# Top-p graph kernel: small weights loaded ahead, row sums and adjacency remainders moved to TensorE

## Chip, cores and metric

The kernel runs on one core of a Trainium2 chip. The metric is the device time of one execution in microseconds (us); the kernel before takes 906.29 us (median of three runs). TensorE (PE) multiplies matrices into PSUM, VectorE (DVE) and ScalarE (ACT) do elementwise work, GpSimd (POOL) and SyncE (SP) mostly issue transfers here. PSUM has eight banks of 128 x 512 f32.

## What is computed

2048 nodes with 128 features pass four layers, each added to its input: a masked attention over the adjacency, a mixture of 16 experts (two per node), a graph layer with top-p attention, and a second expert layer. The change touches the passage from the second layer to the third.

```python
x = x + gnn0(layernorm(x), adj)
x = x + experts(layernorm(x))              # two experts' rows per node are summed
X = layernorm(x)                           # enters the third layer:
R = adj + eye(N);  R = R / R.sum(-1)
for n in range(2):
    A = top_p(softmax((X @ W1.T @ W2.T) @ (X @ W3.T).T))   # rows cut at 0.9 of their mass
    Xf = R @ Xf;  Xa = A @ Xa
    Z = Z + Xf @ U1[n].T + Xa @ U2[n].T
x = x + layernorm(X + Z) * g + b
x = x + second_experts(layernorm(x))
```

## The kernel before

All instructions are written out engine by engine in program order; semaphores order the engines among each other, and `nc.Block()` ends with a meeting of all engines. The first block holds the first two layers, the second block the other two.

**End of the first block.** 31 expert blocks of 256 rows pass PE, ACT and DVE; POOL scatters each result to `ys_scratch` in memory (L365, two indirect transfers per block). SP waits until all have landed (L307) and loads them back, two rows per node, in eight transfers (L311) into `yg`. DVE adds both rows and `res` for each of four chunks of 512 nodes (L609, L610) and takes the statistics (L115).

**Start of the second block.** SP loads the small weights `W1`, `W2`, `W3`, `U1`, `U2` (L1096 to L1101); PE transposes them and ACT copies them out (L1888 to L1894, L1692 to L1700). Meanwhile DVE makes mean and inverse deviation (L133 to L139, L121 to L125) and normalises 16 tiles of 128 nodes into `h` (L1221). PE transposes `h` (L1908, `turn_x`), DVE and ACT copy the result to `xnT`, and PE makes the keys and queries (L1913 `make_kk`, L1917 `make_qq`).

**The groups.** Rows are handled in eight groups g of two tiles s. In the first of the two steps a tile's logits (L1928) go to banks 0 to 3, DVE takes the row maximum (L1273 to L1277, `row_max`), ACT takes the exponential (L1730, `exp`), and only then may PE write the next tile's logits. `group(0, g)` on DVE finds the threshold, takes the next tile's row maximum, makes the two masks (L1498), raises flags, takes the row maximum after that, reads the flags that PE has summed (L2030, L1526 to L1533) and lets PE turn the masks (L2003).

**The product with the adjacency.** `make_ab(q)` (L1972) makes, for a chunk q of four tiles, two products of `xnT` with `U1`: one stays in f32 (`hacc`, L1766), the other is split into three bf16 parts that PE multiplies with the bf16 adjacency. ACT copies the first part (L1768), DVE subtracts it (L1252, `rest`), ACT copies the second part (L1773, `second`), DVE subtracts again (L1259, `third`). `rx_first(0)` (L1935, 96 products) needs all of them, and in group 0 DVE takes its result (`take_w(0)`, L1362) after the row maximum of tile (0,1,1) and before it reads the flags. POOL adds the identity to the 16 diagonal blocks of the adjacency (L1137) before that.

## Time and profile before

| What | us |
|---|---|
| median of three runs (906.08 to 907.62) | 906.29 |
| the profiled execution | 908.57 |
| its span | 906.6 |
| busy in the span: PE / DVE / ACT / POOL | 721.8 / 677.7 / 475.4 / 221.7 |
| last scatter issued, first load of `ys_scratch` issued | 298.62, 301.02 |
| first logits of the top-p steps | 331.73 |
| group 1 of the first step begins on DVE | 368.70 |

Busy time is a sum over stages with different limits. The stage that the change touches lies between 298 us and 377 us, about a twelfth of the span; after it the eight groups, the second step and the last layer follow without change. Between the span and the execution's own time lie 2.0 us.

### The profile page before, as it was taken

How to read it: one execution, taken by the hardware profiler on the slowest of the kernel's cores; microseconds unless marked ns; L12 is line 12 of the kernel's file. 1: busy time of each engine (PE TensorE's matmuls, PEld its weight loads, DVE VectorE, ACT ScalarE, POOL GpSimd, SP SyncE). 2: the span in 40 equal slices, each digit the busy share in tenths (PEclk: the TensorE clock that was granted, in tenths of full speed). 3: DMA queues.
4: the chain of work that ended last, by engine and by line, in shares of the span. 5: the costliest groups of instructions: out<-in, count | busy, mean ns of one | idle time of the engine just before them, and what ended most of it. 6: DMA issues, size and time to landing. Idle time of an engine off the chain costs nothing.

```text
span 906.6 us, 15368 instructions
## 1 busy us (share of the span) xinstructions
PE 721.8 (80%) x5089; PEld 532.6 (59%) x5091; DVE 677.7 (75%) x2322; ACT 475.4 (52%) x699; POOL 221.7 (24%) x477
## 2 busy tenths in 40 slices
PE   4999999689999077799999786967769788775294
PEld 2455555448998045567778485755437576675153
DVE  6658678724444458889872879999799999996768
ACT  4777686215555034466563563749587586602141
POOL 3401330334666250000000132143151341500000
PEclk9999999689999579999999998879798897798588
DMA  8664000065886300000000000000000003001001
GB/s 160 101 97 73 25 22 4 25 199 166 234 234 182 110 19 1 0 2 1 1 1 2 0 3 1 2 1 1 1 1 1 2 2 94 1 1 31 0 1 46
DMA packets 50436, 41.91 MB, mean 46 GB/s; under 512 B 7376, under 2 KB 48208, under 8 KB 50352
## 3 DMA queue, kind: packets, MB, share of 16 engines
q1 hardware_dynamic: 33136, 21.00, 8.3%
q0 software_dynamic: 11456, 14.62, 7.7%
q10 hardware_dynamic: 5760, 5.27, 2.4%
q8 instruction: 40, 0.66, 0.3%
q14 instruction: 44, 0.36, 0.1%
HBM read 39.69 MB, written 9.57 MB: 54 GB/s over the span
## 4 chain that ended last, share of the span: by engine, by line
DVE 39%; PE 16%; issue 4%; ACT 3%; DVEq 1%; SPq 0%; DMA 0%; POOLq 0%; POOL 0%; ACTq 0%
DVE big L1498 6%; PE bank L1928 4%; DVE cand L1412 4%; DVE rm L1267 3%; PE bank L2020 3%; PE bank L2003 3%; DVE cand L1273 3%; DVE hacc L1407 2%; DVE cand L1432 2%; DVE big L1487 2%; DVE top L1427 2%; DVE big L1484 2%; PE bank L1935 2%; ACT big L1760 1%; PE bank L2184 1%
## 5 line engine op out<-in xcount | busy, mean ns | idle before, releaser
L2003 PE MATMUL bank<-ident,big 128*128 128x128 f32 x512 | 81.5, 310 | 35.2 <-DVEq L1533 26.3
L1760 ACT ACTIVATE big<-bank 128x512 f32<-128x512 f32 x128 | 70.7, 597 | 73.4 <-PE bank L2003 73.3
L2003 PEld LDWEIGHTS bank<-ident,big 128*128 128x128 f32 x512 | 62.9, 157 | 62.4 <-DVEq L1533 27.4
L1935 PE MATMUL bank<-parts,adjT 128*128 128x128 bf16 x1536 | 93.3, 225 | 7.8 <-DVE parts L1259 4.3
L1935 PEld LDWEIGHTS bank<-parts,adjT 128*128 128x128 bf16 x1536 | 91.6, 101 | 10.5 <-issue 6.6
L1928 PE MATMUL bank<-kk,qq 64*128 64x512 f32 x256 | 78.0, 736 | 15.7 <-ACT big L1730 15.6
L1730 ACT ACTIVATE big<-bank,negm 128x2048 f32<-128x2048 f32 x32 | 62.7, 1958 | 50.0 <-DVE fsc L1537 39.9
L1498 DVE SCALAR_TENSOR_TENSOR big<-big,st 128x2048 f32<-128x2048 f32 x32 | 73.9, 2347 | 4.9 <-PE bank L2003 4.9
L365 POOL DMA_INDIRECT ys_scratch<-big,parts x62 | 59.9, 967 | 47.4 <-ACT big L720 37.3
L794 PE MATMUL bank<-big,xn 128*128 128x512 f32 x128 | 62.2, 608 | 5.7 <-DVE big L512 5.7
L778 PE MATMUL bank<-xnT 128*128 128x512 f32 x128 | 62.6, 614 | 2.3 <-DVE xnT L501 2.3
L2020 PEld LDWEIGHTS bank<-xa,big 128*128 128x128 f32 x512 | 58.2, 192 | 4.9 <-issue 4.9
L2020 PE MATMUL bank<-xn,big 128*128 128x128 f32 x512 | 60.3, 276 | 0.0
L931 PE MATMUL bank<-big 128*128 128x256 f32 x248 | 60.1, 386 | 0.0
L2020 PE MATMUL bank<-xa,big 128*128 128x128 f32 x512 | 60.1, 277 | 0.0
L2020 PEld LDWEIGHTS bank<-xn,big 128*128 128x128 f32 x512 | 58.3, 192 | 0.3
L600 DVE TENSOR_TENSOR big<-big,bank 128x512 f32<-128x512 f32 x31 | 21.3, 688 | 46.1 <-ACT big L738 46.1
L512 DVE TENSOR_TENSOR big<-big,adjT 128x1024 f32<-128x1024 f32 x32 | 40.6, 1271 | 19.4 <-ACT big L670 17.3
L359 POOL DMA_INDIRECT xs_scratch<-xa,parts x32 | 35.5, 1109 | 73.3 <-DVE parts L494 64.7
L1928 PEld LDWEIGHTS bank<-kk,qq 64*128 64x128 f32 x256 | 26.3, 221 | 43.7 <-issue 21.6
L931 PEld LDWEIGHTS bank<-big 128*128 128x128 f32 x248 | 45.8, 195 | 5.3
L628 ACT ACTIVATE adjT<-bank 128x1024 bf16<-128x1024 bf16 x32 | 32.5, 1016 | 24.4 <-PE bank L765 24.4
(355 smaller groups left out, 1477.8 us busy)
## 6 DMA issues: line engine op xcount, KB each, us to landing
big<-in_L_ffn_w_dram SPq DMA_DIRECT2D x93, 128.0 KB
big<-in_adj_dram POOLq DMA_DIRECT2D x8, 512.0 KB, 7.4
big<-xs_scratch ACTq DMA_DIRECT2D x31, 132.0 KB
kk<-in_adj_dram POOLq DMA_DIRECT2D x4, 512.0 KB, 8.1
qq<-in_adj_dram POOLq DMA_DIRECT2D x4, 512.0 KB, 10.0
big<-ys_scratch SPq DMA_DIRECT2D x8, 256.0 KB, 4.9
xs_scratch<-hacc SPq DMA_DIRECT2D x9, 132.0 KB
xs_scratch<-hacc ACTq DMA_DIRECT2D x8, 132.0 KB
```

What stands on the lines that cost most here:

```text
L365: pool.indirect_dma_start(ys_dram, bass.IndirectOffsetOnAxis(dest[:, m, a:a + 1], 0), yb[:, m % NB, a, :], None).then_inc(b_st[m % NB], 16)
L512: nc.vector.tensor_tensor(two(pm[:, q % 4, :]), two(e2[:, q % EB, :]), pair_of(p, c), ALU.mult).then_inc(pm_ready, 1)
L778: mm = nc.tensor.matmul(bank[:, 2 * (q % 2) + k, :], xnT[:, jt * P:(jt + 1) * P], xnT[:, c * CH:(c + 1) * CH], start=True, stop=True)
L794: mm = nc.tensor.matmul(bank[:, 4 + c % 2, :], xn[:, jt, :], pm[:, q % 4, k * CH:(k + 1) * CH], start=(jt == 0), stop=(jt == NT - 1))
L931: mm = nc.tensor.matmul(bank[:, b + m % 2, c * SB:(c + 1) * SB], w[:, m % NB, c * P:(c + 1) * P], xsT[:, m % 2, :], start=True, stop=True)
L1498: v = op(nc.vector.scalar_tensor_tensor(out=mk[:, s, :], in0=src[:, s, :], scalar=S1(V_, s), in1=src[:, s, :], op0=ALU.is_ge, op1=ALU.mult ...
L1730: nc.scalar.activation(prob[:, b, s, :], bank[:, 0:4, :].rearrange("p b n -> p (b n)"), ACT.Exp, bias=negm[:, b, s:s + 1], accum_out=Z[:, ...
L1760: nc.scalar.activation(MT[:, 4 * q:4 * q + 4, s * P:(s + 1) * P], bank[:, 5 + q % 2, :].rearrange("p (j i) -> p j i", j=4), ACT.Copy).then ...
L1928: nc.tensor.matmul(bank[:, c, :], qq[lo:lo + DA, (g * G + s) * P:(g * G + s + 1) * P], kk[lo:lo + DA, c * CH:(c + 1) * CH], start=True, st ...
L1935: mm = nc.tensor.matmul(bank[:, b, i * P:(i + 1) * P], adjT[:, jt, t * P:(t + 1) * P], parts[:, k, jt, :], start=(jt == 0 and k == 0), sto ...
L2003: mm = nc.tensor.transpose(bank[:, 5 + q % 2, j * P:(j + 1) * P], mk[:, s, jt * P:(jt + 1) * P], ident[:, :])
L2020: mm = nc.tensor.matmul(bank[:, 7, s * P:(s + 1) * P], MT[:, jt, s * P:(s + 1) * P], src[:, jt, :], start=(jt == 0), stop=(jt == NT - 1))
```

## The change

- The small weights and `ln_b`, `ln_g` are loaded by SP at the end of the first block, into a part of `big` that is free there, and turned by PE and copied by ACT at the end of that block. POOL's 16 additions of the identity move there too, ahead of its scatters.
- The loads of `ys_scratch` move behind the meeting of the engines, four on SP's queue and four on ACT's.
- The sum of the two rows and `res` is made on PE: three 128 x 512 products with the identity accumulate in a bank per chunk, ACT copies the bank to `res`, and DVE takes the statistics from there.
- Half of the 16 tiles are normalised by DVE, half by ACT.
- `rest` and `third` leave DVE. PE forms the remainders in PSUM: it makes the second product once more (`less_ab`: four products with `U1`, then one or two products with minus the identity, `negb`), and ACT copies the second and the third part from there.
- The order on PE and ACT in group 0 is written anew.

PE at the passage between the blocks, before: the weights' transposes and product (L1888 to L1894) stand behind the block's end (the two branches).

```order
L931 MATMUL bank<-big 128x256 x4
L916 MATMUL bank<-big 128x128 x8
L273 UNCONDITIONAL_BRANCH
L1885 UNCONDITIONAL_BRANCH
L1888 MATMUL bank<-ident,big 128x64
L1889 MATMUL bank<-ident,big 64x64
L1891 MATMUL bank<-ident,big 128x128 x4
L1894 MATMUL bank<-big 128x64
L1908 MATMUL bank<-ident,xn 128x128 x16
```

After, they stand ahead of it, and the twelve sums (L1895) ahead of the transposes of `h` (L1911):

```order
L971 MATMUL bank<-ident,big 128x128 x4
L974 MATMUL bank<-big 128x64
L285 UNCONDITIONAL_BRANCH
L1889 UNCONDITIONAL_BRANCH
L1895 MATMUL bank<-big,ident 128x512 x2
L1895 MATMUL bank<-res,ident 128x512
L1895 MATMUL bank<-big,ident 128x512 x2
L1895 MATMUL bank<-res,ident 128x512
L1895 MATMUL bank<-big,ident 128x512 x2
L1895 MATMUL bank<-res,ident 128x512
L1895 MATMUL bank<-big,ident 128x512 x2
L1895 MATMUL bank<-res,ident 128x512
```

The weights' work now precedes the meeting, and PE has the sums to do before it can turn anything.

PE in group 0, before, from the products with `U1` (L1972) to the turning of the masks (L2003); L1928 are logits, L1935 is `rx_first(0)`, L2030 the sum of the flags:

```order
L1972 MATMUL bank<-UT,xnT 128x256 x8
L1928 MATMUL bank<-kk,qq 128x512 x4
L1972 MATMUL bank<-UT,xnT 128x256 x8
L1928 MATMUL bank<-kk,qq 128x512 x4
L1935 MATMUL bank<-parts,adjT 128x128 x96
L1928 MATMUL bank<-kk,qq 128x512 x4
L2030 MATMUL bank<-fl,ones 1x4
L2003 MATMUL bank<-ident,big 128x128 x8
```

After, the last part of the same stretch; L1931 are the logits of tile (0,1,1), L1992 and L1995 the remainders, L2052 the flags, L1938 `rx_first(0)`:

```order
L1980 MATMUL bank<-UT,xnT 128x256 x8
L1992 MATMUL bank<-UT,xnT 128x128 x4
L1995 MATMUL bank<-parts,negb 128x512
L1992 MATMUL bank<-UT,xnT 128x128 x4
L1995 MATMUL bank<-parts,negb 128x512
L1931 MATMUL bank<-kk,qq 128x512 x4
L1992 MATMUL bank<-UT,xnT 128x128 x4
L1995 MATMUL bank<-parts,negb 128x512 x2
L1992 MATMUL bank<-UT,xnT 128x128 x4
L1995 MATMUL bank<-parts,negb 128x512 x2
L2052 MATMUL bank<-fl,ones 1x4
L1938 MATMUL bank<-parts,adjT 128x128 x96
```

`rx_first(0)` moves from ahead of the last logits of group 0 to behind them and behind the sum of the flags, and eight remainders stand among the logits.

ACT in group 0, after, from the exponential of tile (0,0,1) (L1722, L1724) to that of (0,1,0) and on to (0,1,1); L1760 and L1762 copy the products of a chunk, L1767 is `second`, L1771 `third`:

```order
L1722 ACTIVATE cand<-cand,negm 128x64
L1724 ACTIVATE big,Z<-bank,negm 128x2048
L1760 ACTIVATE hacc<-bank 128x512
L1762 ACTIVATE parts<-bank 128x512
L1767 ACTIVATE parts<-bank 128x512 x2
L1771 ACTIVATE parts<-bank 128x512 x2
L1760 ACTIVATE hacc<-bank 128x512
L1762 ACTIVATE parts<-bank 128x512
L1760 ACTIVATE hacc<-bank 128x512
L1762 ACTIVATE parts<-bank 128x512
L1722 ACTIVATE cand<-cand,negm 128x64
L1724 ACTIVATE big,Z<-bank,negm 128x2048
```

The copies of chunk 1 have moved behind the exponential of (0,0,1), and the copies of chunks 2 and 3, which stood ahead of `second`, follow two copies each of `second` and `third`.

The diff, cut to its core (the moved weights' code reads the same in its new place):

```diff
 # first block, SP
-                for k in range(NB):
-                    sp.wait_ge(b_st[k], 32 * ((MB - 1 - k) // NB + 1))
-                for c in range(NC):
-                    for k in range(2):
-                        rows = ys_dram[k * N + c * CH:k * N + (c + 1) * CH, :].rearrange("(t p) d -> p t d", p=P)
-                        sp.dma_start(yg[:, k, c * TPC:(c + 1) * TPC, :], rows).then_inc(b_got[c], 16)
+                sp.dma_start(raw[0:DA, :], L1_gnn_W3).then_inc(c_ld, 16)
...
 # first block, DVE
-                for c in range(NC):
-                    dve.wait_ge(b_got[c], 32)
-                    ts = slice(c * TPC, (c + 1) * TPC)
-                    ch.link(nc.vector.tensor_tensor(yg[:, 0, ts, :], yg[:, 0, ts, :], yg[:, 1, ts, :], ALU.add))
-                    nc.vector.tensor_tensor(res[:, ts, :], res[:, ts, :], yg[:, 0, ts, :], ALU.add).then_inc(b_x, 1)
...
 # second block, DVE
+                for c in range(NC):
+                    dve.wait_ge(b_x, c + 1)
+                    tile_stats(ch, res, range(c * TPC, (c + 1) * TPC))
...
-                for t in range(NT):
-                    nc.vector.tensor_scalar(h[:, t, :], res[:, t, :], mean[:, t:t + 1], rstd[:, t:t + 1], ALU.subtract,
-                                            ALU.mult).then_inc(c_xn, 1)
+                nc.vector.scalar_tensor_tensor(out=nmr[:, :], in0=mean[:, :], scalar=-1.0, in1=rstd[:, :],
+                                               op0=ALU.mult, op1=ALU.mult).then_inc(c_xn, 1)
+                for c in range(NC):
+                    for t in range(c * TPC, c * TPC + 2):
+                        nc.vector.tensor_scalar(h[:, t, :], res[:, t, :], mean[:, t:t + 1], rstd[:, t:t + 1],
+                                                ALU.subtract, ALU.mult).then_inc(c_xn, 1)
...
 # second block, ACT
+                load_y(act, 1)
+                for c in range(NC):
+                    act.wait_ge(c_sum, c + 1)
+                    nc.scalar.activation(chunk_of(resflat, c), bank[:, 4 + c, :], ACT.Copy).then_inc(b_x, 1)
+                act.wait_ge(c_xn, 1)
+                for c in range(NC):
+                    for t in range(c * TPC + 2, (c + 1) * TPC):
+                        nc.scalar.activation(h[:, t, :], res[:, t, :], ACT.Identity, bias=nmr[:, t:t + 1],
+                                             scale=rstd[:, t:t + 1]).then_inc(c_xn_a, 1)
...
                 exp(0, 0, 0)
+                take_qq(0, 3)
                 take_ab(0)
+                exp(0, 0, 1)
                 take_ab(1)
-                second(0)
-                exp(0, 0, 1)
+                for q in range(2):
+                    second(q)
+                for q in range(2):
+                    third(q)
                 take_ab(2)
-                second(1)
                 take_ab(3)
-                second(2)
-                second(3)
...
 # second block, PE
+                for c in range(NC):
+                    pe.wait_ge(b_got[c], 32)
+                    ts = slice(c * TPC, (c + 1) * TPC)
+                    for k, v in enumerate((yg[:, 0, ts, :], yg[:, 1, ts, :], res[:, ts, :])):
+                        mm = nc.tensor.matmul(bank[:, 4 + c, :], ident[:, :], v.rearrange("p t d -> p (t d)"),
+                                              start=(k == 0), stop=(k == 2))
+                    mm.then_inc(c_sum, 1)
...
+                def less_ab(q, j):
+                    b = 4 + j + 2 * (q % 2)
+                    if j:
+                        pe.wait_ge(ab_mid, q + 1)
+                    else:
+                        pe.wait_ge(ab_part, 2 * q + 2)
+                    for i in range(TPC):
+                        nc.tensor.matmul(bank[:, b, i * P:(i + 1) * P], tile_of(xnT, q * TPC + i), UT[:, 1, :],
+                                         start=(i == 0), stop=False)
+                    for k in range(j + 1):
+                        mm = nc.tensor.matmul(bank[:, b, :], negb[:, :], flat_parts(k, q), start=False, stop=(k == j))
+                    mm.then_inc(ab_last if j else ab_rest, 1)
...
                 make_ab(0)
+                logits(0, 0, 1)
                 make_ab(1)
-                logits(0, 0, 1)
+                for q in range(2):
+                    less_ab(q, 0)
+                logits(0, 1, 0)
+                for q in range(2):
+                    less_ab(q, 1)
                 make_ab(2)
                 make_ab(3)
-                logits(0, 1, 0)
+                for q in range(2, NC):
+                    less_ab(q, 0)
+                logits(0, 1, 1)
+                for q in range(2, NC):
+                    less_ab(q, 1)
+                pe.wait_ge(ab_fin, NC)
+                flag_sum(0)
                 rx_first(0)
-                logits(0, 1, 1)
-                flag_sum(0)
```

## Rows read from the trace of the kernel before

**Rows 1.** Timeline: start us, us, engine, line, operation, count [idle before, releaser]; end of block one
```profile
286.32 0.38 SPq L292 DMA_DIRECT2D big<-in_L_ffn_w_dram  x1
...
298.62 0.97 POOL L365 DMA_INDIRECT ys_scratch<-big,parts  x1 [0.30 <-issue]
301.02 5.12 SPq L311 DMA_DIRECT2D big<-ys_scratch  x8
304.81 0.69 DVE L609 TENSOR_TENSOR big<-big 128x512 f32<-128x512 f32 x1 [10.64 <-DMA big<-ys_scratch]
...
307.78 0.69 DVE L609 TENSOR_TENSOR big<-big 128x512 f32<-128x512 f32 x1 [0.64 <-DMA big<-ys_scratch]
...
313.68 0.87 DVE L115 BATCH_NORM_STATS2 stats<-res 128x6 f32<-128x128 f32 x4
```
**Rows 2.** Timeline, start of block two up to the first logits
```profile
315.06 1.28 ACT L1690 ACT_TABLE_LOAD   x1 [19.01 <-PEq L273]
...
315.09 0.19 DVE L133 TENSOR_TENSOR mean<-stats 128x16 f32<-128x16 f32 x1 [0.54 <-PEq L273]
...
318.48 4.19 DVE L1221 TENSOR_SCALAR xn<-res,mean,rstd 128x128 f32<-128x128 f32 x16
...
321.58 0.37 PE L1888 MATMUL bank<-ident,big 64*128 64x64 f32 x1 [26.20 <-DMA big<-in_L_gnn_U_dram]
...
323.65 3.67 PE L1908 MATMUL bank<-ident,xn 128*128 128x128 f32 x16
...
329.06 2.74 PE L1913 MATMUL bank<-xnT,small 128*128 128x512 f32 x6
...
331.73 1.99 PE L1928 MATMUL bank<-kk,qq 64*128 64x512 f32 x8
```
**Rows 3.** Windows: stretch, length, busy PE, PEld, DVE, ACT, POOL, PEclk, DMA, GB/s
```profile
298.00:300.00 2.00, 0.00 (x0) 0.00 (x0) 0.00 (x0) 0.00 (x0) 1.29 (x2) 0.50 0.08 33
...
326.00:328.00 2.00, 2.00 (x9) 1.64 (x8) 0.85 (x2) 0.85 (x2) 2.00 (x7) 0.61 0.00 0
...
358.00:359.00 1.00, 1.00 (x18) 1.00 (x17) 1.00 (x1) 1.00 (x2) 0.00 (x0) 0.86 0.00 0
```
**Rows 4.** Groups by line and form on ACT: busy us, mean ns, idle before
```profile
L637 ACT ACTIVATE xa<-res,nmr,rstd 128x128 f32<-128x128 f32 x16 | 6.6, 482 | 2.2 <-DVE nmr L432 2.2
...
L1768 ACT ACTIVATE parts<-bank 128x512 bf16<-128x512 f32 x4 | 2.4, 598 | 0.0
```
**Rows 5.** Timeline, prices on PE from other places; f32 products have two records each
```profile
185.74 10.52 PE L890 MATMUL bank<-adjT,onesb 128*1 128x512 bf16 x48
...
520.65 1.16 PE L2118 MATMUL bank<-UT,xnT 128*128 128x128 f32 x8 [1.98 <-DVE xn L1567]
...
530.64 5.53 PE L1935 MATMUL bank<-parts,adjT 128*128 128x128 bf16 x96
```
**Rows 6.** Timeline, POOL's first scatter of expert results and its additions of the identity
```profile
212.39 0.97 POOL L365 DMA_INDIRECT ys_scratch<-big,parts  x1 [20.12 <-ACT big L720]
...
323.71 6.19 POOL L1137 TENSOR_TENSOR adjT<-adjT,identb 128x128 bf16<-128x128 bf16 x16 [7.61 <-DMA lng<-in_L_gnn_ln_g_dram]
```
**Rows 7.** Timeline, group 0 of the first step
```profile
337.18 3.72 PE L1972 MATMUL bank<-UT,xnT 128*128 128x256 f32 x16 [0.69 <-ACT qq L1713]
...
345.48 1.95 ACT L1730 ACTIVATE big<-bank,negm 128x2048 f32<-128x2048 f32 x1
...
346.46 1.99 PE L1972 MATMUL bank<-UT,xnT 128*128 128x256 f32 x8 [1.72 <-DVE big L1252]
...
354.68 7.15 PE L1935 MATMUL bank<-parts,adjT 128*128 128x128 bf16 x96 [4.30 <-DVE parts L1259]
...
366.08 0.61 DVE L1362 SCALAR_TENSOR_TENSOR hacc<-bank,rinv,hacc 128x128 f32<-128x128 f32 x2
...
368.70 0.35 DVE L1427 MAX8 top<-cand 128x8 f32<-128x64 f32 x2
```
**Rows 8.** Timeline, group 1: its first mask and what it waited for
```profile
376.90 2.35 DVE L1498 SCALAR_TENSOR_TENSOR big<-big,st 128x2048 f32<-128x2048 f32 x1 [1.45 <-PE bank L2003]
```

More of the change, by code:

```diff
@@ L265, in build @@
             "t_done", "t_out", "h_done", "sil_done", "g_ready", "d_done", "y_out", "x_done"))
+        DA = L1_gnn_W1.shape[0]
+        STEPS = L1_gnn_U1.shape[0]
+        raws = big[:, 8192:8192 + 3 * P + 2 * STEPS * D]
+        raw, raw1, raw2 = (raws[:, k * P:(k + 1) * P] for k in range(3))
+        rawU = raws[:, 3 * P:].rearrange("p (k d) -> p k d", k=2 * STEPS)
+        wkk = small
+        wqq = sb("wqq", [P, 2 * DA])
+        UT = sb("UT", [P, 2 * STEPS, D])
+        lng = sb("lng", [P, D])
+        negb = sb("negb", [P, P], BF16)
+        c_ld, c_ldg, c_wt, c_wt_out, c_id = (sem("c_" + v) for v in ("ld", "ldg", "wt", "wt_out", "id"))
         def pair_of(jp, c):
@@ L360, in _ @@
                                                     xg[:, t % (2 * TPC), :], None).then_inc(scattered[c % 2], 16)
+                nc.gpsimd.memset(negb[:, :], 0.0)
+                pool.drain()
+                nc.gpsimd.affine_select(out=negb[:, :], in_=negb[:, :], compare_op=ALU.not_equal, fill=-1.0, base=0,
+                                        pattern=[[-1, P]], channel_multiplier=1).then_inc(c_id, 1)
+                pool.wait_ge(rsum_done, NC)
+                for t in range(NT):
+                    d = adjT[:, t, t * P:(t + 1) * P]
+                    nc.gpsimd.tensor_tensor(d, d, identb[:, :], ALU.add).then_inc(c_id, 1)
                 for m in range(MB):
@@ L1450, in group @@
                     vV = op(nc.vector.tensor_reduce(S(V_), TV, AX_X, ALU.min))
-                    if n == 0 and g == 0:
-                        third(1)
-                        for q in range(2, NC):
-                            rest(q)
-                            third(q)
                     if n == 0 and g + 1 < NG:
@@ L1540, in _ @@
                 take_qq(0, 2)
-                rest(0)
                 row_max(0, 0, 1)
-                third(0)
-                rest(1)
                 for g in range(NG):
@@ L1817, in _ @@
                         exp(0, g + 1, 0)
+                    if g == 0:
+                        for q in range(2, NC):
+                            second(q)
+                        for q in range(2, NC):
+                            third(q)
+                    if g + 1 < NG:
                         exp(0, g + 1, 1)
```

153 lines of the change are left out of this document (64 added, 89 removed).

## Prediction, made before the changed kernel was timed

> **What bounds the kernel now.** I read the page's busy shares first, then the timeline from the last scatter to the second group, then the windows for the clock. At the passage nothing is computed between the last scatter's issue (298.62) and 304.81, when the first pair of loads has landed [rows 1]. VectorE then sums, takes statistics until 314.55, makes the deviations (315.09 to 318.48) and normalises until 322.67 [rows 1, 2]. PE cannot turn the finished tiles before its small weights, which land at 321.58; their work ends at 323.65, the transposes at 327.32, and the first logits begin at 331.73 [rows 2]. In group 0 VectorE is the bound: it makes the remainders with ACT in between, PE waits 4.30 for the last of them before the 96 products [rows 7], and group 1 begins at 368.70, 36.97 after the first logits. What counts is therefore when the first logits begin, how long the stretch from there to group 1 becomes, and one wait in group 1 [rows 8]. All later stages follow DVE in order and are shifted by the sum.
>
> **Edits that cost nothing.** The weights' nine transfers go to SP's queue behind the last expert load (286.32) and have until 301.02, when SP issued its next one [rows 1]; in their old place the issues and the landing took from about 315 to 321.58. PE and ACT do the weights' work behind the last block: ACT is free 19.01 before 315.06, at 296.05, and its table load of 1.28 and four short copies [rows 2] end near 299.2. POOL is busy to 299.59 and the load of the results waits for the landing at 301.02 [rows 1], so they are covered; without this cover the table load and copies would cost some 2.5. POOL's 16 additions (6.19) move ahead of its expert scatters, where it was idle for 20.12 [rows 6]; the weights they need are long final. SP and ACT issue four loads each instead of eight from SP (5.12). ACT has nothing else to do there, and what follows waits for PE.
>
> **First part of the sum: the entry.** DVE's sums (0.69 and 0.69 a chunk, beside 0.87 for statistics) leave. PE gets twelve f32 products of 128 x 512. Three of these take 2.74 [rows 2], so twelve take 10.9 at the full clock of 2.4 GHz. But PE has been idle, and the granted clock in 298 to 300 is 0.50, that is 1.2 GHz [rows 3]. When PE began at 321.58 after its long idle, the clock rose inside the window 326 to 328 (mean 0.61, so near 327.6): 6.0 after the work began; after 354.68 it rose inside 358 to 359 (mean 0.86, near 358.3), 3.6 after [rows 2, 3, 7]. Work at half speed for 3.6 to 6.0 loses 1.8 to 3.0. From 304.8 the sums end at 317.5 to 318.7; I take 318.0, the middle. Then ACT's copy (0.6), the last statistics (0.87), the deviations (3.4) and one short operation for the bias (0.2): 323.1. ACT normalises eight tiles at 0.41 each (6.6 for 16) [rows 4], 3.3 in all, while DVE does the other eight in 2.1: the last tile is ready at 326.4. PE follows chunk by chunk, and its last four transposes (a quarter of 3.67) end at 327.3, against 327.32 before. So the two gains of the passage, weights ahead and normalisation halved, are eaten by sums that are later than VectorE's. PE is idle again from 318.0 to about 323.9, so keys and queries again start at half clock; it comes back 3.6 to 6.0 later, at 327.5 to 329.9, against 327.6. That is -0.1 to +1.1. With the sums' 0.6 to either side, the first logits move by -0.8 to +1.9; I take **+0.3**, near the row at 327.6.
>
> A rule of the Trainium skill speaks against one half of this. ScalarE: Activation LUTs, section Rules for kernel authors, gives add and multiply to VectorE rather than ScalarE. Here the tile costs 0.41 on ACT and 0.26 on DVE, which agrees in direction; but left to DVE alone the 16 tiles would take 4.2 and the entry would end about 0.9 later. By rows the split is the better choice, and the sum goes by them.
>
> **Second part: from the first logits to group 1.** DVE loses eight passes of about 0.69 and the waits between them, but the order on PE and ACT has a new chain. I count from the first logits. The exponential of tile (0,0,1) began 13.75 after them [rows 7]; one `make_ab` (1.86, half of 3.72) fewer lies ahead, so it begins at 11.7 and with its accumulator read ends at 13.8. Only then ACT copies chunk 1 (two copies of 0.6, which overlap a little, 1.1) [rows 4]: 14.9. PE makes the first remainder of chunk 1, four products with `U1` (1.16) and one bf16 product (10.52 / 48 = 0.22) [rows 5], less the overlap of the ends, 1.25: 16.2. Logits (0,1,0), 1.95: 18.1. Two second remainders of 1.4: 20.9. Two `make_ab`: 24.7. ACT's copies of chunk 3: 25.8. The exponential of (0,1,0), 2.4 with its short one ahead and the accumulator's read, queued behind these copies on ACT: 28.2. Logits (0,1,1), 1.95: 30.1. VectorE, whose masks are done by then, waits for these logits, so its saved passes buy nothing. Two more second remainders, 2.8: 32.9. The last third part, 0.6: 33.5, and the flags, 0.2. Now `rx_first(0)`: 7.15 before, with the clock down at its start, 5.53 at full clock elsewhere [rows 5, 7]. PE has been busy up to it, so I take 5.5: 39.2. DVE may take its result only then, and from that operation to group 1 passed 2.6 (366.08 to 368.70). Group 1 begins 41.8 after the first logits instead of 36.97: **+4.9**. Before, the 96 products ran under VectorE's row maximum and masks; that cover is gone.
>
> The clock has two more places. PE waits from about 12 to 14.9, for chunk 1's copies. After an idle time of 1.72 ahead of 346.46 the clock stayed at full, after 4.30 ahead of 354.68 it fell [rows 3, 7]; 2.9 lies between. If it falls, 1.8 to 3.0 are lost on the chain. Bounds 0 and 3.0; I take **+1.5**. In group 1 the first mask waited 1.45 for turned masks [rows 8], and PE was then at half clock after an idle time; now PE is idle there only 2.6. Bounds -1.45 and 0; I take **-0.4**.
>
> **Sum.** 0.3 + 4.9 + 1.5 - 0.4 = +6.3. Against the profiled execution's own 908.57 that is 914.9; against the median of 906.29, which is 2.3 lower, it is 912.6. The lower bound is -0.8 + 4.9 - 1.45 = +2.65, or 908.9; the upper 1.9 + 4.9 + 3.0 = +9.8, or 916.1.
>
> **Rivals.** (A) Not slower: TensorE keeps its full clock through the passage. It decides at the first sum: if the clock is 1.00 there and stays, the sums end at 315.7, the last tile is ready at 324.1, the last transposes end at 324.6 and keys and queries take 4.4 as before, so the logits begin at 329.0, 2.7 earlier; group 0 gives +4.9, the dip is gone and group 1 returns 1.45: +0.75, 907.0, with some 3.5 to either side from the unshown costs (903.5 to 910.5). For it: PE turns the weights at 295 to 299, which shortens the idle time. Against it: the window 298 to 300 stands at 0.50 three us after the last product [rows 3], and the loads cannot come before 304.8.
>
> (B) The late clock everywhere: 6.0 after each start and a dip in group 0, the upper bound, with a further 1 us if the 96 products, too, begin at half clock (7.15): 917.
>
> (C) The sums stay at half clock all the way, 21.8 instead of 13.2: 8.6 more, 921. The Trainium skill, TensorE: Matmul & The Clock Gate, section Loop structure matters more than you think, marks a loop that waits for a transfer ahead of its products as one in which TensorE runs cold. The rows bear this out for the first product only: a pair of loads lands within 3.0 of the one before (304.81, 307.78) [rows 1], while a chunk's three products take 5.5 at half clock, so after the first chunk PE finds its data there and works without a break.
>
> **How the numbers follow.** My forecast, the chain in group 0 with the entry about level, gets 0.78, A 0.14, B 0.05, C 0.03. Predicted is the forecast's 912.6. The range, 908.4 to 916.0, is the forecast's own with its bounds; it takes in the upper end of A and leaves out the rest, B's end and C, together under 0.2. A measurement of this kernel can tell 0.2% (1.8 us) from no change. Faster than 904.5 is the low end of A: 0.04. Within 0.2% is the middle of A: 0.08. Slower is all else: 0.88.
>
> **What would show it.** In the new profile: weights' products near 295 to 299 on PE and no wait for them; `big` loads at the same 301 to 306; sums with a clock of 0.50 for the first 3.6 to 6.0 and an end near 318; the last transposes of `h` near 327 and the first logits within 2 of 332; the row maximum of (0,1,1) some 29 after these logits, with VectorE idle ahead of it; `rx_first(0)` behind the flags' sum, begun about 33.7 after, and VectorE idle for about 6 ahead of `take_w(0)`, with PE as its releaser; group 1 about 42 to 43 after the first logits. From group 1 on, each group takes as long as before. The prediction is wrong if the sums run at full clock from the start, if the logits begin before 330, or if `take_w(0)` does not wait for the 96 products.

## The result, and the profile after

The changed kernel takes 916.23 us (median of 10 runs, 912.49 to 921.17), the kernel before 906.91 on the same chips: a ratio of 1.0105, with a 95% interval of 1.008 to 1.0131. The profiled execution took 916.17, with a span of 914.4 against 906.6. The direction was forecast; the size, +6.3, was too small by 3.0, measured between the medians (+9.3). The two profiled executions that the table compares lie 7.6 apart, since the one before was 1.7 above its median.

| us | before | after | difference | forecast |
|---|---|---|---|---|
| first load of the results issued | 301.02 | 304.87 | +3.85 | 0 |
| first sum (before: on DVE) | 304.81 | 309.47 | +4.66 | 0 |
| first logits | 331.73 | 336.46 | +4.73 | +0.3 |
| first mask of group 1, counted from there | 45.17 | 51.08 | +5.91 | +6.0 |
| end of the span | 906.6 | 914.4 | +7.8 | +6.3 |

At the first mask of group 1 the kernel is 10.6 late (376.90 [rows 8] and 387.54); 2.8 come back by the end of the span, nearly all in the second step.

**The passage between the blocks.** The timeline of the changed kernel, selected rows with the same columns as [rows 1]; L392 is POOL's scatter, L1106 the loads, L1895 the sums (first and last rows), L1691 the copy to `res`, L1911 the transposes of `h`, L1931 the logits:

```profile
298.10 0.97 POOL L392 DMA_INDIRECT ys_scratch<-big,parts  x1 [0.30 <-issue]
298.18 0.28 ACT L771 ACTIVATE wqq<-bank 128x128 f32<-128x128 f32 x1
304.74 0.10 POOL L1146 MEMSET first<- 128x1 f32 x1 [5.67 <-POOLq L285]
304.87 2.08 SPq L1106 DMA_DIRECT2D big<-ys_scratch  x4
304.88 2.18 ACTq L1106 DMA_DIRECT2D big<-ys_scratch  x4
309.47 3.78 PE L1895 MATMUL bank<-big,ident 128*128 128x512 f32 x4 [11.33 <-DMA big<-ys_scratch]
...
321.74 1.02 PE L1895 MATMUL bank<-res,ident 128*128 128x512 f32 x2
322.80 0.60 ACT L1691 ACTIVATE res<-bank 128x512 f32<-128x512 f32 x1 [1.98 <-PE bank L1895]
...
327.51 2.13 DVE L1242 TENSOR_SCALAR xn<-res,mean,rstd 128x128 f32<-128x128 f32 x8
327.63 3.19 ACT L1695 ACTIVATE xn<-res,nmr,rstd 128x128 f32<-128x128 f32 x8 [4.24 <-DVE nmr L1238]
328.65 3.59 PE L1911 MATMUL bank<-ident,xn 128*128 128x128 f32 x16 [5.89 <-DVE xn L1242]
```

The weights' copies end at 298.46, as forecast. But between 299.07 and 304.74 no engine does anything, and what releases POOL is its own queue (POOLq), at the block's line L285. Busy time leaves that out. The records of this one line show it: line, queue, operation, count, shortest/median/longest ns, start. After:

```profile
L285 POOLq DRAIN  x1: 8461/8461/8461, 295.7 to 295.7; - x1
L285 ACTq DRAIN  x1: 307/307/307, 298.2 to 298.2; - x1
L285 SPq EVENT_SEMAPHORE  x1: 17/17/17, 304.7 to 304.7; - x1
```

And the same line of the kernel before:

```profile
L273 POOLq DRAIN  x1: 11663/11663/11663, 296.1 to 296.1; - x1
L273 DVEq DRAIN  x1: 17/17/17, 314.8 to 314.8; - x1
```

Ahead of the meeting each engine drains its queue. POOL's drain ended at 295.7 + 8.46 = 304.2, 5.1 after its last scatter; before, it even ended at 307.8, 8.2 after, but DVE came to the meeting only at 314.8, behind the sums. This cover left with the sums, and it could be read in the old trace. Counted from the last scatter's issue, the first load came 2.4 later before and 6.8 later after: 4.4 lost, of which a last scatter that came 0.5 earlier hides a part.

The sums began at half clock, as forecast; the granted clock (windows, columns as in [rows 3]) came back 5.5 after their start:

```profile
314.00:315.00 1.00, 1.00 (x3) 0.48 (x2) 0.00 (x0) 0.01 (x1) 0.00 (x0) 0.51 0.01 4
315.00:316.00 1.00, 1.00 (x3) 0.44 (x3) 0.38 (x2) 0.59 (x1) 0.00 (x0) 1.00 0.00 0
```

**Group 0 and the start of group 1**, timeline after, selected rows, in answer to [rows 7, 8]; L1992 is a remainder, L1938 the 96 products, L1368 `take_w(0)`, L2025 the masks' turning, L1499 the first mask:

```profile
351.18 1.16 PE L1992 MATMUL bank<-UT,xnT 128*128 128x128 f32 x8 [2.91 <-ACT parts L1762]
352.48 3.68 PE L1931 MATMUL bank<-kk,qq 64*128 64x512 f32 x8
...
366.98 2.75 DVE L1279 MAX8 cand<-bank 128x8 f32<-128x256 f32 x8 [3.88 <-PE bank L1931]
371.46 5.53 PE L1938 MATMUL bank<-parts,adjT 128*128 128x128 bf16 x96
377.10 0.61 DVE L1368 SCALAR_TENSOR_TENSOR hacc<-bank,rinv,hacc 128x128 f32<-128x128 f32 x2 [6.92 <-PE bank L1938]
379.01 1.22 PE L2025 MATMUL bank<-ident,big 128*128 128x128 f32 x8 [2.01 <-DVEq L1534]
380.16 3.50 PE L1931 MATMUL bank<-kk,qq 64*128 64x512 f32 x8
387.54 2.35 DVE L1499 SCALAR_TENSOR_TENSOR big<-big,st 128x2048 f32<-128x2048 f32 x1 [1.41 <-PE bank L2025]
```

After a wait of 2.91 for chunk 1's copies, logits (0,1,0) take 3.68 instead of 1.99, since the granted clock falls to 0.50: the dip, +1.7. VectorE waits 3.88 for the last logits and 6.92 for the 96 products.

**What came back.** In the second step of the kernel before, 96 products began at half clock; the windows there and at the same place after:

```profile
520.00:525.00 5.00, 4.35 (x44) 4.34 (x45) 4.93 (x12) 3.38 (x5) 3.69 (x8) 0.71 0.01 3
```

```profile
530.00:535.00 5.00, 3.91 (x61) 3.90 (x62) 4.89 (x11) 3.04 (x4) 3.96 (x10) 1.00 0.01 3
```

Those products took 7.15 before and 5.52 after: 1.6 of the 2.8. The rest is not followed here. Each side is one execution, and the medians lie further apart than these two, so it is not shown that the 2.8 come back in every execution.

### The profile page after: what moved, and what is told of

It is laid out like the page before. It is cut to its first block, busy times and chain, and to the rows that moved or that the text cites. A ratio compares the mean times of both kernels' runs of the same rounds, so it can differ in the third digit from the quotient of the medians.

```text
span 914.4 us, 15560 instructions
## 1 busy us (share of the span) xinstructions
PE 740.9 (81%) x5187; PEld 543.5 (59%) x5191; DVE 666.6 (73%) x2299; ACT 482.9 (53%) x715; POOL 221.9 (24%) x477
## 4 chain that ended last, share of the span: by engine, by line
DVE 37%; PE 20%; issue 4%; ACT 4%; DVEq 1%; DMA 0%; POOLq 0%; POOL 0%; ACTq 0%
DVE big L1499 6%; PE bank L1931 5%; DVE cand L1418 4%; PE bank L2042 4%; PE bank L2025 4%; DVE rm L1273 3%; DVE hacc L1413 3%; DVE big L1488 2%; DVE cand L1279 2%; DVE big L1485 2%; DVE cand L1438 2%; PE bank L1895 1%; DVE top L1433 1%; ACT big L1754 1%; PE bank L1938 1%
## 5 line engine op out<-in xcount | busy, mean ns | idle before, releaser
L2025 PE MATMUL bank<-ident,big 128*128 128x128 f32 x512 | 81.5, 310 | 32.6 <-DVEq L1534 23.6
L2025 PEld LDWEIGHTS bank<-ident,big 128*128 128x128 f32 x512 | 62.8, 156 | 59.6 <-DVEq L1534 24.7
L1938 PE MATMUL bank<-parts,adjT 128*128 128x128 bf16 x1536 | 90.0, 221 | 3.5 <-DVE xnT L1368 3.5
L1931 PE MATMUL bank<-kk,qq 64*128 64x512 f32 x256 | 78.2, 738 | 16.7 <-ACT big L1724 16.7
L1938 PEld LDWEIGHTS bank<-parts,adjT 128*128 128x128 bf16 x1536 | 88.3, 99 | 5.5 <-DVE xnT L1368 3.8
L1724 ACT ACTIVATE big<-bank,negm 128x2048 f32<-128x2048 f32 x32 | 62.7, 1958 | 50.1 <-DVE fsc L1538 41.6
L1499 DVE SCALAR_TENSOR_TENSOR big<-big,st 128x2048 f32<-128x2048 f32 x32 | 73.9, 2347 | 4.9 <-PE bank L2025 4.9
L392 POOL DMA_INDIRECT ys_scratch<-big,parts x62 | 59.9, 967 | 36.1 <-ACT big L738 26.3
L1931 PEld LDWEIGHTS bank<-kk,qq 64*128 64x128 f32 x256 | 26.4, 221 | 44.7 <-ACT big L1724 22.1
L1279 DVE MAX8 cand<-bank 128x8 f32<-128x256 f32 x128 | 44.0, 417 | 10.3 <-PE bank L1931 10.3
```

The source lines that it names most:

```text
L392: pool.indirect_dma_start(ys_dram, bass.IndirectOffsetOnAxis(dest[:, m, a:a + 1], 0), yb[:, m % NB, a, :], None).then_inc(b_st[m % NB], 16)
L1279: v = op(nc.vector.max(cand[:, b, s, q:q + 8], bank[:, c, j * 256:(j + 1) * 256]))
L1499: v = op(nc.vector.scalar_tensor_tensor(out=mk[:, s, :], in0=src[:, s, :], scalar=S1(V_, s), in1=src[:, s, :], op0=ALU.is_ge, op1=ALU.mult ...
L1724: nc.scalar.activation(prob[:, b, s, :], bank[:, 0:4, :].rearrange("p b n -> p (b n)"), ACT.Exp, bias=negm[:, b, s:s + 1], accum_out=Z[:, ...
L1931: nc.tensor.matmul(bank[:, c, :], qq[lo:lo + DA, (g * G + s) * P:(g * G + s + 1) * P], kk[lo:lo + DA, c * CH:(c + 1) * CH], start=True, st ...
L1938: mm = nc.tensor.matmul(bank[:, b, i * P:(i + 1) * P], adjT[:, jt, t * P:(t + 1) * P], parts[:, k, jt, :], start=(jt == 0 and k == 0), sto ...
```

## Experiments

All numbers of the table are from the profiled runs but for the ratio (to the kernel before, with its 95% interval). "Mask" is the first mask of group 1, counted from the first logits. First loads and logits are counted from the start of the span; the last scatter itself starts between 296.0 and 299.1 in these runs (303.50 in e12), so stages are compared from a common event where that matters.

| kernel | ratio | first load | first logits | mask |
|---|---|---|---|---|
| before | 1 | 301.02 | 331.73 | 45.17 |
| after | 1.0105 (1.008 to 1.0131) | 304.87 | 336.46 | 51.08 |
| e1 loads before the meeting | 1.0062 (1.0046 to 1.0077) | 301.31 | 333.12 | 51.03 |
| e2 sums too | 1.0036 (1.0023 to 1.0048) | 300.05 | 331.68 | 49.41 |
| e3 old group 0 | 1.0032 (1.002 to 1.0044) | 305.74 | 336.22 | 44.82 |
| e4 weights and halves on before | 0.9954 (0.9941 to 0.9967) | 300.98 | 326.89 | 44.90 |
| e5 additions behind | 1.0157 (1.0136 to 1.0177) | 311.73 | 342.72 | 51.03 |
| e6 `take_w(0)` later | 1.0068 (1.0044 to 1.0093) | 305.28 | 336.35 | 47.16 |
| e7 weights, no halves | 0.9986 (0.9971 to 1.0002) | 300.16 | 329.24 | 46.54 |
| e8 one queue | 1.0093 (1.0069 to 1.0116) | 304.43 | 335.01 | 51.03 |
| e9 drain half way | 1.0069 (1.0044 to 1.0095) | 302.53 | 333.73 | 49.38 |
| e10 drain twice | 1.0106 (1.0074 to 1.0137) | 304.38 | 334.91 | 51.02 |
| e11 turn by chunks | 0.9958 (0.9941 to 0.9976) | 298.40 | 325.81 | 45.19 |
| e12 three repairs, four drains | 1.0109 (1.0078 to 1.014) | 306.42 | 336.53 | 47.16 |
| e13 three repairs, one drain | 1.0009 (0.9986 to 1.0031) | 301.32 | 332.51 | 45.52 |
| e14 sums on PE only | 1.0003 (0.9988 to 1.0017) | 301.46 | 332.77 | 44.93 |

**e1.** The changed kernel with the loads back on SP in the first block.

```diff
 # second block, SP and ACT
-                load_y(sp, 0)
-                load_y(act, 1)
 # first block, SP, behind the small weights
+                for k in range(NB):
+                    sp.wait_ge(b_st[k], 32 * ((MB - 1 - k) // NB + 1))
+                for c in range(NC):
+                    for k in range(2):
+                        ...
+                        sp.dma_start(yg[:, k, c * TPC:(c + 1) * TPC, :], rows).then_inc(b_got[c], 16)
```

> Theory (POOL's drain): the second block cannot begin before POOL's queue has drained, and that drain ended at 304.2 in the changed kernel (from 295.7, 8.46 long, 5.1 after POOL's last scatter ended at 299.07) and at 307.8 in the kernel before (8.2 after its last scatter), where the loads of the results ran beside it. With the eight loads back on SP ahead of the meeting they are issued near 300.7 and land as before, but the sums stand behind the meeting: it comes with the drain, near 304.5 if the loads don't lengthen the drain and near 308 if they do, so the first sum begins between 304.9 and 308.4 instead of 309.47, and the kernel takes 911.7 to 915.2. Rival (only the late issue of the loads counts, the drain waits for something the loads bring to an end): the first sum at 304.8 and 911.6. Second rival (passing from one block to the next costs the 5.7 us that lay ahead of POOL's first instruction, from whichever engine comes last): SP comes last near 306, the first sum near 311.9, 918.7.

The first sum began at 306.72. Here POOL's drain ended at 305.0, 5.1 after the last scatter, and SP came last, behind its eight issues:

```profile
L285 POOLq DRAIN  x1: 8452/8452/8452, 296.5 to 296.5; - x1
L285 SPq DRAIN  x1: 122/122/122, 306.3 to 306.3; - x1
```

The passage costs 0.3 behind the last drain, not 5.7: the second rival falls. The first falls too, since early loads alone don't let the sums start at 304.8, and they neither shortened nor lengthened POOL's drain. But the meeting waited for SP's issues here, so this run doesn't show the drain as the bound by itself.

**e2.** e1, with the sums, ACT's copies and the statistics in the first block as well (the same lines, moved).

> The loads, the sums on PE, ACT's copies and the statistics all stand in the first block; everything else is as in the changed kernel. Theory (POOL's drain is the whole of the missed entry): sums from 304.8, as the prediction had it, the last statistics near 318.8, the meeting behind them costs half a us, since the drain has ended by then, and the first logits begin at 331.5 to 332.5 instead of 336.46; with group 0 as it is (group 1 42.9 after the logits) the kernel takes 911.5 to 912.5. Rival (the sums themselves or the clock made the entry late): the logits stay behind 334 and the kernel above 914.

Sums from 303.95, first logits at 331.68, 912.05 us: the entry's loss is gone as soon as loads and sums stand ahead of the meeting. That it lies so close to the forecast's 332.0 is luck in part: the sums began 0.9 earlier than its 304.8, since the last scatter came 1.0 earlier, and 27.7 passed from there to the logits instead of 27.2. The mask, too, comes 1.7 earlier after the logits than in the changed kernel. After the same wait of 2.91, logits (0,1,0) ran here without the dip:

```profile
346.40 1.16 PE L1996 MATMUL bank<-UT,xnT 128*128 128x128 f32 x8 [2.91 <-ACT parts L1774]
347.70 1.99 PE L1935 MATMUL bank<-kk,qq 64*128 64x512 f32 x8
```

**e3.** The changed kernel with `rest` and `third` on VectorE and the old order on PE and ACT in group 0.

```diff
+                rest(0)
                 row_max(0, 0, 1)
+                third(0)
+                rest(1)
...
-                for q in range(2):
-                    less_ab(q, 0)
+                make_ab(2)
+                make_ab(3)
                 logits(0, 1, 0)
...
-                flag_sum(0)
                 rx_first(0)
+                logits(0, 1, 1)
+                flag_sum(0)
```

> The changed kernel with the remainders of group 0 back on VectorE and the old order on PE and ACT there; the entry stays the changed one. Theory (the chain of remainders on PE and ACT and the wait for the 96 products cost 5.9, apart from the entry): group 1 begins 37 after the first logits instead of 42.87, the first logits stay at 336.5, and the kernel takes 910.3. Rival (the chain costs only the fall of the clock in it, 1.7, and the rest goes with the late entry): group 1 not before 40 after the logits, 914 or more.

The mask comes 44.82 after the logits, with the entry as late as in the changed kernel: the new chain costs 6.3 by itself (1.7 of it the dip), whenever it starts.

**e4.** The kernel before, with weights and additions ahead and the normalisation halved; sums, loads and group 0 unchanged. L642 is the first sum on VectorE, L133 the deviations, L1252 the normalisation, L1943 the logits.

> The kernel before with only the edits that should cost nothing: small weights loaded and turned ahead, POOL's additions ahead, normalisation halved between VectorE and ACT; loads, sums and statistics stay on VectorE in the first block, group 0 as before. Theory: statistics end at 314.55 as before, the deviations at 318.7, the last tile at 322.0, its transposes at 322.9, and the first logits at 327.3 to 328.6, since the clock has risen less far; so 3.1 to 4.4 under the kernel before, 902.5 to 903.8 where that takes 906.9. Rival (PE at half clock from a later start eats it): logits at 330.5 or later, under 1.2 gained.

```profile
304.86 0.69 DVE L642 TENSOR_TENSOR big<-big 128x512 f32<-128x512 f32 x1 [10.57 <-DMA big<-ys_scratch]
...
315.01 0.19 DVE L133 TENSOR_TENSOR mean<-stats 128x16 f32<-128x16 f32 x1 [0.55 <-PEq L285]
318.18 2.14 DVE L1252 TENSOR_SCALAR xn<-res,mean,rstd 128x128 f32<-128x128 f32 x8
...
326.89 1.99 PE L1943 MATMUL bank<-kk,qq 64*128 64x512 f32 x8
```

Logits 4.84 earlier than before, 904.5 us. This part of the change is a gain, and this kernel beats both.

**e5.** The changed kernel with POOL's additions behind its scatters.

```diff
-                pool.wait_ge(rsum_done, NC)
-                for t in range(NT):
-                    ...
                 for m in range(MB):
                     ...
+                pool.wait_ge(rsum_done, NC)
+                for t in range(NT):
+                    ...
```

> The changed kernel with POOL's 16 additions of the identity put back behind its scatters, still in the first block. In the changed kernel POOL's queue drained 5.1 us after its last scatter had ended. Theory (the drain waits for the scatters, so other work on POOL runs under it): the additions, 6.2 us, run from 299.1 to 305.3 beside what the drain waits for, the drain ends with them, the meeting comes near 305.5 instead of 304.7, and the kernel takes 0.8 more, 917.0 where the changed one takes 916.2. Rival (the drain is a price of some 5 us after POOL's last instruction, whatever that is): the meeting near 310.5 and the kernel 5.8 slower, 922. In the same trace: with no scatter right ahead of it, the drain itself should last under 1 us by the theory.

```profile
299.76 6.15 POOL L393 TENSOR_TENSOR adjT<-adjT,identb 128x128 bf16<-128x128 bf16 x16
311.60 0.10 POOL L1146 MEMSET first<- 128x1 f32 x1 [5.69 <-POOLq L285]
```

My theory fell, and the rival's 922 came: the drain still ends 5.2 after POOL's last instruction (305.91 to 311.1), though the scatters were over 6 us earlier. It isn't time in which scatters finish beside other work.

**e9 and e10** asked what it is then. e9 has one drain more, behind the 16th block's scatters; e10 has one behind the last scatter.

```diff
                     for a in range(2):
                         pool.indirect_dma_start(ys_dram, ...).then_inc(b_st[m % NB], 16)
+                    if m == MB // 2:                # e9
+                        pool.drain()
+                pool.drain()                        # e10
```

> The run with the additions behind the scatters has shown that POOL's drain at the meeting lasts some 5.2 after POOL's last instruction, whatever that is. This kernel is the changed one with one drain more on POOL, behind the scatters of the 16th of 31 blocks. Theory (a drain pays for each indirect transfer issued since the drain before it: 5.1 for 62 here, 8.2 for 94 in the kernel before, which has no drain between its two rows of scatters; 0.08 each): the drain half way takes 2.6, POOL is level again by the end, and the drain at the meeting, for 30 scatters, takes 2.5; the meeting comes near 302.1 instead of 304.74, and the kernel takes 2.6 less, 913.6 where the changed one takes 916.2. Rival (a drain behind transfers is a fixed price of some 5): the meeting no earlier than 304.7, or later by what POOL has not caught up of 5, and 916 to 919.

> The changed kernel with a drain written out right behind POOL's last scatter, just ahead of the meeting's own. Theory (the first drain behind the scatters pays, the next has nothing left): the written drain takes the 5.1, the meeting's own under 0.5, the meeting stays near 304.8 and the kernel at 916.2. Rival (the meeting's own drain costs 5.1 whatever ran before): the meeting near 309.8 and 921.

e9, the meeting's drain and the written one:

```profile
L285 POOLq DRAIN  x1: 5889/5889/5889, 296.3 to 296.3; - x1
L395 POOLq DRAIN  x1: 5250/5250/5250, 254.3 to 254.3; - x1
```

e10:

```profile
L285 POOLq DRAIN  x1: 196/196/196, 303.8 to 303.8; - x1
L394 POOLq DRAIN  x1: 8464/8464/8464, 295.0 to 295.0; - x1
```

A drain's record begins ahead of the last scatters; counted from the end of the last scatter, e9's take 2.7 for 32 scatters and 2.6 for 30, and the first load is issued at 302.53. In e10 the second drain has nothing left to do (0.2). So POOL's first drain pays for the indirect transfers issued since the drain before it, here about 0.08 each: 5.1 for 62. The kernel before has 94 behind its drain and 8.2, as its 32 transfers of the second layer's input count too; in the changed kernel those lie ahead of the drain at L381, which came over from the second block with the making of `negb`. The rate is not a rule (e12, and the last section).

**e8.** The changed kernel with all eight loads on SP, behind the meeting (e1's loop in place of `load_y(sp, 0)`, and no `load_y(act, 1)`).

> The changed kernel with all eight loads of the results on SP's queue, still behind the meeting. In the changed kernel, with four on SP and four on ACT, the first sum begins 4.6 after the first issue (304.87 to 309.47); in the kernel before, with all on SP, the first pair had landed 3.8 after it (301.02 to 304.81). Theory (two queues share the transfers, so the first pair lands with the ones behind it): the first sum 3.8 after the issue, near 308.7, the sums keep TensorE busy from there, and the kernel takes 0.8 less, 915.4. Rival (no difference): the first sum 4.6 after the issue. Second rival (issuing eight from one queue, 5 us, holds up the later chunks): the first sum earlier, the last one not.

```profile
304.43 6.29 SPq L1128 DMA_DIRECT2D big<-ys_scratch  x8
308.38 3.78 PE L1899 MATMUL bank<-big,ident 128*128 128x512 f32 x4 [10.73 <-DMA big<-ys_scratch]
```

3.95 from issue to sum instead of 4.6. All traces agree on that order: 3.93 to 4.17 with one queue (e8, e12, e13), 4.43 to 4.68 with two (after, e3, e5, e6, e9, e10). A gain further on is not shown: the sums end 17.0 after the issue here, 17.9 in the changed kernel, but 17.1 in e3 and e10 with two queues, and the ratio moved within its interval.

**e6.** One condition on VectorE.

```diff
-                    if n == 0 and g == 0:
+                    if n == 0 and g == 1:
                         dve.wait_ge(c_resb, NT)
                         take_w(0)
```

> The changed kernel with one step of VectorE moved: it takes the result of the first 96 products in group 1 instead of group 0, so it no longer waits for them (6.92) ahead of the flags. Theory (half of the wait is TensorE's own queue): VectorE begins group 1 near 373 instead of 379.05, TensorE turns the masks at 377.0, as soon as the products end, instead of 379.01, and without the idle time the logits behind them run at full clock (1.99 instead of 3.50); the first mask of group 1 begins near 384.0 instead of 387.54. So 3.5 less, 912.7 where the changed kernel takes 916.2. Rival A (TensorE's order alone is the bound and the clock falls all the same): 2.0 less, 914.2. Rival B (the wait was VectorE's own loss): the whole 6, 910.

```profile
376.67 1.04 PE L2025 MATMUL bank<-ident,big 128*128 128x128 f32 x8
377.64 1.99 PE L1931 MATMUL bank<-kk,qq 64*128 64x512 f32 x8
...
383.51 2.35 DVE L1499 SCALAR_TENSOR_TENSOR big<-big,st 128x2048 f32<-128x2048 f32 x1 [1.51 <-PE bank L2025]
```

The mask comes 3.9 earlier after the logits: PE turns the masks without its idle 2.01 and the next logits run at full clock. The other 3 of VectorE's 6.92 lay under PE's own order. The dip is there as before (3.53).

**e7 and e11** take e4 apart. e7 leaves all 16 tiles to VectorE. e11 is e7 with one wait changed:

```diff
-                        if n == 0:
-                            pe.wait_ge(c_xn, t + 1)
+                        if n == 0 and i == 0:
+                            pe.wait_ge(c_xn, (c + 1) * TPC)
```

> The kernel before with the weights and POOL's additions ahead, but all 16 tiles normalised on VectorE. Beside the run with the halves (first logits 326.89, last tile there 321.49): theory, the 16 tiles at 0.26 end at 322.4 and the last transposes 0.9 behind them, so the logits come 0.9 later, near 327.8, and the kernel takes 0.9 more than with the halves, still 3.9 less than the kernel before. Rival (TensorE's clock sets the entry, not the tiles): the logits at 326.9 as with the halves.

> The kernel with the weights ahead and all tiles normalised on VectorE had its first logits at 329.24, 2.35 later than with the halves, though its last tile was only 0.9 later; TensorE turned its tiles one by one as they came from 318.24, and the granted clock came back near 326.4, 8.2 after that start, against some 2.8 after 319.32 with the halves, where it turned the tiles of a chunk in one go. This kernel is the one without the halves, with TensorE waiting for all four tiles of a chunk before it turns them. Theory (the pauses between single tiles hold the clock down): the clock returns before 325 and the logits begin near 327.8, 1.4 earlier. Rival (the clock's return varies from start to start, whatever the order): no nearer than 329 on the mean, and the time within 0.1% of that kernel's.

e7's windows:

```profile
324.00:326.00 2.00, 2.00 (x3) 0.78 (x3) 0.00 (x0) 0.60 (x1) 2.00 (x6) 0.50 0.00 0
326.00:328.00 2.00, 2.00 (x5) 0.86 (x4) 1.06 (x2) 0.00 (x0) 2.00 (x6) 0.80 0.00 0
```

e11's:

```profile
320.00:322.00 2.00, 2.00 (x8) 1.40 (x7) 1.59 (x5) 0.60 (x1) 1.69 (x5) 0.57 0.00 0
322.00:324.00 2.00, 2.00 (x7) 0.80 (x5) 0.66 (x1) 0.60 (x1) 2.00 (x6) 1.00 0.00 0
```

e7's logits come 2.35 later than e4's, not 0.9. Counted from the meeting (POOL's first instruction) they come after 14.5 in e7, 13.0 in e11, 11.9 in e4. Where four tiles are turned in one go the clock came back 4.6 after PE's start instead of 8.6, and the logits come 1.6 earlier; the ratios (0.9958 and 0.9986) agree, with intervals that just touch. That the pauses between single tiles cause it is likely, but rests on one trace of each. e7's mask, besides, comes 1.4 later after the logits than e11's: its 96 products took 8.05 instead of 7.15. The halved tiles themselves are worth the last 1.0 of the entry, which the whole kernel's time doesn't show beside e11.

**e12 and e13** put the repairs together: e8, e6, and drains on POOL; e12 after blocks 8, 16, 24 and 28, e13 once, as in e9.

> The changed kernel with the three places mended that the runs have shown: POOL drained after blocks 8, 16, 24 and 28, so that 6 scatters are left for the meeting's drain (0.08 each, 0.5); all loads on SP's queue; VectorE takes the first 96 products in group 1. Theory (the three are separate terms): the meeting near 300, the loads wait for the scatters' landing until 300.5, the first sum near 304.4 instead of 309.47 (5.1 less), the first logits near 331.4, and 3.5 less in group 1: 8.6 under the changed kernel, 907.6, level with the kernel before; the sums on PE and the remainders there still buy nothing. Rival (the terms overlap, since a later stage waits for something else): 910 or more. Second rival (TensorE, idle for less time between the blocks, keeps its clock, and the sums end earlier): under 906.

> The run with four drains brought POOL so far behind (its last scatter issued at 303.50 instead of 298.10, since a drain for 16 or 8 scatters still took 2 to 3.5) that its entry stood where the changed kernel's does; it did not try whether the terms add up. This one has a single drain half way, all loads on SP's queue and VectorE's step in group 1. Theory (separate terms): the meeting near 302.2, the first issue 302.5, the first sum 3.9 behind it at 306.4 instead of 309.47, the first logits near 333.2, and 3.5 less in group 1: 6.6 under the changed kernel, 909.6, a ratio of 1.002 to the kernel before. Rival (terms overlap): 912 or more, 1.005.

In e12 a drain for 16 or 8 scatters still took 2 to 3.6, so 0.08 each is wrong for few. POOL fell behind, its last scatter 5.4 later than in the changed kernel:

```profile
303.50 0.97 POOL L392 DMA_INDIRECT ys_scratch<-big,parts  x1 [0.30 <-issue]
306.42 5.49 SPq L1130 DMA_DIRECT2D big<-ys_scratch  x8
```

Its entry stood where the changed kernel's did; the profiled run took 912.6, the median of its widely spread runs (912.6 to 922.6) is 916.2. It says nothing on the sum of the terms. e13 does: nearly all that the change had lost to the kernel before comes back, down to 1.0009, where separate terms gave 1.002. In its trace the first logits come at 332.51 (333.2 expected) and the dip is absent (mask 45.52, 1.6 less than in e6), which no repair aimed at; so it bears out the separate terms to within some 2 us, not closer.

**e14.** e4 with one edit more, the sums on PE (e2's lines) ahead of the meeting.

> The kernel with weights and additions ahead and the normalisation halved on the kernel before (0.9954 of its time), with one edit more: the sums on PE and ACT instead of VectorE, still ahead of the meeting; group 0 as before. It prices the sums alone. Theory: they end 4 later than VectorE's, the first logits come near 331.7 instead of 326.89, as in the run with loads and sums ahead of the meeting, and group 1 36.6 after; so nearly all that the weights and halves gain is gone and the kernel takes what the kernel before takes, 0.998 to 1.001. Rival (TensorE, warm from the sums, gives it back at the keys and in group 0): 0.996 or less.

First logits 5.9 later than e4's, 5.4 if counted from the first load: the last statistics end at 320.3 instead of 314.5. Sums on PE cost what weights and halves gain.

## Why the prediction was right in sign and wrong in size

- **Edits that cost nothing: the failed step.** It said that the table load and the copies were covered because "the load of the results waits for the landing at 301.02". The loads had been moved behind the meeting, and the sum went on "From 304.8" as if they had not. Its own list of signs, "`big` loads at the same 301 to 306", fails with that. In their place the runs showed POOL's drain, which the meeting waits for: first load at 304.87, +3.85 (e5, e9 and e10 show it for the drain, e2 that the loss is gone once loads and sums stand ahead of the meeting). "SP and ACT issue four loads each" was priced at nothing too; the first sum came 4.60 after the first issue instead of 3.79, +0.8, of which one queue gives back 0.4 to 0.7 (e8, e12, e13). The two make the first sum's +4.66. The weights themselves were free (e4).
- **The entry's other terms held.** Twelve sums took 13.3 (309.47 to 322.76) where 13.2 was taken; from first sum to logits 27.0, forecast 27.2. With loads and sums ahead of the meeting 27.7 passed (e2). That sums on PE end later than VectorE's, and eat both gains, is shown by e14.
- **First logits to group 1: right in mechanism and sum.** `rx_first(0)` began 35.0 after the logits (33.7 + 1.5 forecast), VectorE idle 6.92 ahead of `take_w(0)`, and group 1's first mask +5.91 (+6.0 with the dip and the mask's term). The mask's wait did not shrink (1.41 for 1.45, forecast -0.4): PE idled 2.01 and fell to half clock. It cancels with the rest, which moved group 1 by +5.9 where 4.9 + 1.5 had been forecast. The dip was 1.7 (1.5), but that it came is luck: the wait ahead of logits (0,1,0) was 2.91 or 2.92 in all ten kernels with the new group 0, and the clock fell in seven of them and stayed full in e2, e9 and e13. What decides it stays open. e3 shows the chain's price alone.
- **Left out:** 2.8 that came back in the second step. The forecast carried its sum to the end of the kernel, and without them it would have been further off: +10.6 stood at group 1's mask.
- **Slips in the sums,** none of them the miss: 13.75 less 1.86 is 11.9, not 11.7; 41.8 less 36.97 is 4.8; -0.1 to +1.1 with 0.6 to either side is -0.7 to +1.7; and the stated range, 908.4 to 916.0, is not the 908.9 to 916.1 of its own bounds.
- **Rivals.** A fell: the sums began at half clock. B asked for late clocks; the time is near its 917, by another mechanism. C fell: only the first 5.5 were cold. The Trainium skill, TensorE: Matmul & The Clock Gate, section Loop structure matters more than you think, marks a loop that waits for a transfer ahead of each product as one whose products run cold; here the trace agrees for the first chunk alone, since the transfers were done (DMA share 0.01 in 314 to 315) before the products were.
- **The tile's split.** The Trainium skill, ScalarE: Activation LUTs, section Rules for kernel authors, gives add and multiply to VectorE. One tile does cost more on ACT (3.19 for eight, 2.13 on VectorE), yet with half of them there e4's logits came 1.0 earlier after the meeting than e11's.

## What to carry to other kernels

Before work is moved behind a meeting of engines, read the queue records of the meeting's own line for every engine: a drain that ends under another engine's work becomes the start of everything once that work is gone. After many indirect transfers on GpSimd, keep transfers and sums that don't depend on the meeting ahead of it. An edit bundle should be priced edit by edit: here weights ahead and halved tiles gain 0.46%, and the sums behind the meeting and the new group 0 lose 1.5% between them.

## What the runs showed of the hardware

- GpSimd's drain behind indirect transfers ended 5.1 us after the last of 62 (after, e1, e10), 2.6 after the last of 30 and 2.7 after the last of 32 (e9), and 8.2 after 94, with 16 loads on the same queue (before). It took 5.2 in e5, though the last scatter had ended 6.2 before; a second drain took 0.2 (e10).
- Few transfers cost more than 0.08 each: 1.6 for 6, 2.1 for 8, 2.8 and 3.6 for 16 (e12). The drain written at L381 took 6.0 behind 32 scatters and 16 loads on the same queue. What a drain does in this time stays open.
- The Trainium skill, Perfetto Trace Analysis, section DMA Instruction — SWDGE (GPSIMD), says that such an instruction's record ends when its descriptors are generated, not when the data has moved. The trace agrees: the last scatter's record ends at 299.07, and in 299 to 300 the DMA engines have a busy share of 0.17.
- TensorE's granted clock came back between 2.9 (e4) and 8.6 us (e7) after a start; the prediction had reckoned with 3.6 to 6.0. Pauses between single tiles went with the late return (e7 and e11). After a wait of 2.9 the clock fell in seven traces and not in three.
